# Expert units of 64 slots, two to a tile, in the column halves of TensorE

## The chip, the cores and the metric

The kernel runs on one core of one Trainium2 chip. The metric is the device time of one execution in microseconds (us). One execution of the kernel was profiled; its rows are shown further down.

## The reference

A vision tower of one layer, for 64 images of 64 x 64 x 3. What matters here is its last part, a mixture of experts over T = 64 x 17 = 1088 tokens of width 192, with 8 experts of hidden width 768:

```python
logits = xt @ Ws + bs                       # xt: the layer-normalised tokens, (1088, 192)
probs = jax.nn.softmax(logits, axis=-1)
routes = jnp.argmax(probs, axis=-1)         # one expert for each token
prob_max = jnp.max(probs, axis=-1)
h = gelu(einsum('td,edf->etf', xt, W1) + b1[:, None, :], approximate=False)
y = einsum('etf,efd->etd', h, W2) + b2[:, None, :]
out = take_along_axis(y, routes[None, :, None], axis=0)[0] * prob_max[:, None]
```

The result is added to the tokens. Ahead of it stand the patch embedding and an integer-quantised attention with 12 heads; the change touches neither. All of the expert part is in float32.

## The kernel before

The work is written for each engine by hand as one stream of instructions; streams meet in counting semaphores (`wait_ge(semaphore, value)`, `then_inc`). Nothing plans or reorders them: the order in the text of an engine's block is its order of issue.

Only the chosen expert is computed for a token. The tokens are sorted by expert into slots. Each expert gets a whole number of tiles of 128 slots, so at most `SLOT_TILES` = (1088 + 8 x 127) // 128 = 16 tiles are needed, and all 16 are always computed; empty slots are dropped by the store.

Routing: VectorE works out each token's slot (`dest`, L1206). GpSimd scatters the tokens with their mean, reciprocal deviation and probability to a table `slots` in memory (L415, nine indirect DMAs), and SP's queue reads the slots of tiles 2 to 15 back (L338, L339). Tiles 0 and 1 go another way: VectorE makes 18 one-hot blocks (`to_slot`, L1209), and TensorE multiplies the tokens by them (`fill_slots`, L688); ScalarE copies the result out (L1527). VectorE then makes the table of each tile's expert (`tile_expert`, L1216), from which engines load an expert number into a register when they need it.

The expert loop, for each tile t with k = t % 2 as the buffer:
- VectorE `normalise` (L1226) and `expert_weights` (L1234, L1235), which copies the expert's W1 with its bias row b1 into `w1_tile[k]`;
- TensorE `turn_tokens` (L701), two transposes, and ScalarE `tokens_out` (L1515);
- TensorE `first_product` (L714): W1 is the held (stationary) operand in blocks of 128 columns, the 128 tokens are the moving one, so the hidden activations come out already turned; b1 comes in as a row of the product;
- ScalarE `gelu` (L1522) from PSUM to `h_t[k]`;
- TensorE `second_product` (L725): `h_t` is held, W2 moves, 192 columns, six times;
- VectorE `finish` (L1241, L1246): adds b2, scales by the probability, adds the token; GpSimd `store` (L425) scatters the rows to the output.

TensorE's order in the loop is tokens of t+2, first product of t+1, second product of t. GpSimd, VectorE and ScalarE follow it through semaphores. The weights are loaded near the start (L324 to L328), the fill of the slot table and the rows of b2 after the attention (L331, L333).

Of the kernel before, what the change touches and what calls it, by code (L numbers as in the profile page):

```python
# [7 lines left out]
ALU = mybir.AluOpType  # L8
ACT = mybir.ActivationFunctionType
# [30 lines left out]
def vit_tower(nc, x, cls_tok, tok_w, tok_b, w_qkv, b_qkv, w_proj, b_proj, ws, bs, w1, b1, w2, b2, out):  # L40
# [21 lines left out]
    SLOT_TILES = (T + E * 127) // 128  # L62
    SLOTS = SLOT_TILES * 128
# [5 lines left out]
    with ExitStack() as ctx:  # L69
# [9 lines left out]
        w1_sb = sb("w1_sb", [128, E, 2, F])  # L79
# [57 lines left out]
        xg = part(area_a, 0, [SLOT_TILES, PAYW])  # L137
        o = SLOT_TILES * PAYW
# [3 lines left out]
        o += 512  # L142
        w1_tile = [part(area_a, o + 2 * F * i, [2, F]) for i in range(2)]
        o += 4 * F
# [6 lines left out]
        slot_row = part(area_a, o, [SLOT_TILES], U32)  # L151
        o += SLOT_TILES
        to_slot = [part(area_a, o + NT * 128 * i, [NT, 128]) for i in range(BY_PE)]
        o += BY_PE * NT * 128
        assert o <= RA + RB
        b2_rows = part(area_c, 2304, [E, C])
# [15 lines left out]
        exp_c = cols(1)  # L172

# [23 lines left out]
        lg, ex, hot, rk = (part(area_a, 8000 + NT * E * i, [NT, E]) for i in range(4))  # L197
        hot_b = part(area_a, 8000 + NT * E * 4, [NT, E], BF16)
        te = part(area_a, 8000 + NT * E * 5, [SLOT_TILES, E])
# [7 lines left out]
        te_idx = sb("te_idx", [128, SLOT_TILES])  # L207
        slot_idx = sb("slot_idx", [128, 128])
        tile_expert = sb("tile_expert", [128, SLOT_TILES], I32)
# [3 lines left out]
        def bank_b(b):  # L213
# [4 lines left out]
        w_in, tokw_in, tokb_in, small_in, w1_in, w2_in, b2_in = (sem(n) for n in ("w_in", "tokw_in", "tokb_in", "small_in", "w1_in", "w2_in", "b2_in"))  # L218
# [24 lines left out]
        to_slot_ready, xg0_psum, xg0_ready, rows_ready, xg_ready, xgt_psum, xgt_ready, w1_tile_ready, g1_psum, h_ready, g2_psum, y_b_done, y_done, stored, stored1 = (sem(n) for n in (  # L243
            "to_slot_ready", "xg0_psum", "xg0_ready", "rows_ready", "xg_ready", "xgt_psum", "xgt_ready", "w1_tile_ready", "g1_psum", "h_ready", "g2_psum", "y_b_done", "y_done", "stored", "stored1"))
# [41 lines left out]
        LG0_BANK = 5  # L286
        H0_BANK = (7, 6, 7, 6, 7)
# [22 lines left out]
        def _(sp):  # L310
# [13 lines left out]
            sp.dma_start(w1_sb[0:HALF, :, 0, :], w1[:, 0:HALF, :].rearrange("e d f -> d e f")).then_inc(w1_in, 16)  # L324
# [17 lines left out]
        def _(pool):  # L342
# [85 lines left out]

            for t in range(SLOT_TILES):
                store(t, t % 2)  # L430
            pool.wait_ge(stored, 16 * SLOT_TILES // 2)
            pool.wait_ge(stored1, 16 * SLOT_TILES // 2)

        @block.tensor
# [1132 lines left out]
```

## Time and profile before

| what | value |
|---|---|
| median of 3 runs | 257.36 us (257.26 to 261.19) |
| the profiled execution | 259.98 us |
| its span in the trace | 258.2 us |
| TensorE busy | 195.7 us, 76% |
| VectorE busy | 164.7 us, 64% |
| ScalarE busy | 114.9 us, 44% |
| GpSimd busy | 43.0 us, 17% |

The span runs from the first to the last instruction of the trace. PE is TensorE's multiplying, PEld its loading of the held operand, DVE is VectorE, ACT ScalarE, POOL GpSimd, SP the engine that only issues DMAs. A DVEq row is VectorE's sequencer. The ends of matmuls are modelled, so neighbouring ones overlap in the records: the distance between starts says more than the duration of one.

### The profile page before, as it was taken

Reading aid. Unit: us, or ns where it says so; the run is one execution under the profiler, and the core shown is the slowest. Engines: PE = TensorE matmul, PEld = TensorE weight load, DVE = VectorE, ACT = ScalarE, POOL = GpSimd, SP = SyncE. Lnnn points to the kernel's source line nnn. Section 1 sums busy time; section 2 is a strip of 40 time slices with the busy share of each in tenths; the row PEclk is TensorE's granted clock in tenths of the full one; section 3 lists DMA queues with packets and bytes.
Section 4 is the critical chain, followed back from the end, with each engine's and each line's share of the span. In section 5 each row is a group of like instructions: output and inputs, shape, how many; then the busy total and the mean of one; then the engine's idle time right before and its main releaser. Section 6 shows DMA issues by size and latency. Waiting matters only on the chain.

```text
span 258.2 us, 4515 instructions
## 1 busy us (share of the span) xinstructions
PE 195.7 (76%) x1583; PEld 177.4 (69%) x1584; DVE 164.7 (64%) x434; ACT 114.9 (44%) x158; POOL 43.0 (17%) x64
## 2 busy tenths in 40 slices
PE   3899755969988944287945133988899999999990
PEld 3899742545788944276942033977899999999990
DVE  0287846689879989979587898943244344344221
ACT  1458182575597899997107410005122222222210
POOL 8401021000000000000000003570113113113112
PEclk9999996897955555579555555899999999999998
DMA  7979999920000000000009200125200000000000
GB/s 242 337 213 214 218 228 305 328 83 0 3 0 1 3 0 0 0 3 3 0 3 261 111 0 0 41 80 153 85 3 15 21 15 6 1 15 15 30 8 0
DMA packets 15521, 19.65 MB, mean 76 GB/s; under 512 B 1320, under 2 KB 13289, under 8 KB 15249
## 3 DMA queue, kind: packets, MB, share of 16 engines
q1 hardware_dynamic: 12944, 17.00, 23.9%
q0 software_dynamic: 1184, 1.69, 2.0%
q10 hardware_dynamic: 1376, 0.75, 1.1%
q8 instruction: 10, 0.16, 0.3%
q14 instruction: 7, 0.05, 0.1%
HBM read 16.14 MB, written 4.03 MB: 78 GB/s over the span
## 4 chain that ended last, share of the span: by engine, by line
PE 47%; ACT 20%; DVE 18%; DMA 6%; issue 5%; POOL 3%; DVEq 0%; POOLq 0%; ACTq 0%
PE ps L714 15%; PE ps L725 11%; PE ps L537 7%; PE ps L484 5%; ACT area_d L1432 4%; DMA area_d<-in_L_tok_W_dram 4%; ACT area_a L1419 4%; PE ps L620 3%; ACT area_c L1352 2%; POOL slots L415 2%; DVE area_c L301 2%; DVE small L892 2%; DVE small L893 2%; ACT area_c L1356 2%; DVE area_a L964 2%
## 5 line engine op out<-in xcount | busy, mean ns | idle before, releaser
L714 PE MATMUL ps<-area_a 96*128 96x128 f32 (+1 forms) x384 | 45.7, 274 | 1.2 <-issue 0.7
L714 PEld LDWEIGHTS ps<-area_a 96*128 96x128 f32 (+1 forms) x384 | 44.2, 191 | 1.7 <-issue 1.0
L725 PE MATMUL ps<-w_sb,area_a 128*128 x192 | 33.7, 326 | 0.0
L725 PEld LDWEIGHTS ps<-w_sb,area_a 128*128 128x128 f32 x192 | 30.9, 190 | 0.0
L537 PE MATMUL ps<-area_c,w_t 96*96 96x512 bf16 (+1 forms) x108 | 22.4, 376 | 8.3 <-DVE area_c L886 8.3
L1522 ACT ACTIVATE area_a<-ps 128x768 f32<-128x768 f32 x16 | 13.0, 812 | 35.3 <-PE ps L714 35.3
L425 POOL DMA_INDIRECT out_dram<-area_a x16 | 17.7, 1106 | 61.9 <-DVE area_a L1246 61.9
L1241 DVE TENSOR_TENSOR area_a<-ps,area_c 128x192 f32<-128x192 f32 x16 | 5.7, 357 | 31.0 <-PE ps L725 31.0
L537 PEld LDWEIGHTS ps<-area_c,w_t 96*96 96x96 bf16 x108 | 12.1, 141 | 18.1 <-DVE area_c L886 9.0
L603 PE MATMUL ps<-identb,area_a 96*102 96x96 bf16 x128 | 11.1, 257 | 13.0 <-ACT area_d L1432 10.7
L603 PEld LDWEIGHTS ps<-identb,area_a 96*102 96x102 bf16 x128 | 9.7, 170 | 14.4 <-ACT area_d L1432 11.6
L484 PE MATMUL ps<-area_d,area_a 128*128 128x192 f32 x96 | 17.1, 328 | 0.7 <-DMA area_d<-in_L_tok_W_dram 0.7
L1364 ACT ACTIVATE area_a<-ps,small 96x512 f32<-96x512 f32 (+1 forms) x18 | 10.9, 647 | 11.6 <-PE ps L537 11.6
L400 POOL PARTITION_ALL_REDUCE small<-small x3 | 1.2, 416 | 89.0 <-DVE small L932 89.0
L484 PEld LDWEIGHTS ps<-area_d,area_a 128*128 128x128 f32 x96 | 15.4, 190 | 1.0 <-DVE area_a L775 0.9
L1234 DVE COPY area_a<-w_sb 97x768 f32 x16 | 9.0, 565 | 10.9 <-issue 8.8
L1515 ACT COPY area_a<-ps 96x256 f32<-96x256 f32 x16 | 5.9, 368 | 22.6 <-PE ps L701 22.6
L441 PE MATMUL ps<-ones_b 128*128 128x128 bf16 x124 | 12.4, 288 | 4.3 <-POOL smalli L376 4.3
L585 PE MATMUL ps<-area_c,area_a 96*119 96x102 bf16 x128 | 13.5, 304 | 1.8 <-DVE area_c L301 1.7
L585 PEld LDWEIGHTS ps<-area_c,area_a 96*119 96x119 bf16 x128 | 13.0, 219 | 2.2 <-DVE area_c L301 2.2
L441 PEld LDWEIGHTS ps<-ones_b 128*128 128x128 bf16 x124 | 11.5, 136 | 3.9 <-POOL smalli L376 3.9
L892 DVE TENSOR_REDUCE small<-area_a 96x1 f32<-96x512 f32 (+2 forms) x18 | 11.6, 645 | 2.2 <-ACT area_a L1364 1.7
(230 smaller groups left out, 364.9 us busy)
## 6 DMA issues: line engine op xcount, KB each, us to landing
w_sb<-in_L_ffn_W_dram SPq DMA_DIRECT2D x2, 2304.0 KB
w_sb<-in_L_ffn_W_dram SPq DMA_DIRECT2D x6, 768.0 KB, 11.8
area_a<-in_x_dram SPq DMA_DIRECT2D x2, 1536.0 KB, 10.1
slots<-area_c SPq DMA_DIRECT2D x1, 1568.0 KB, 8.2
area_a<-slots SPq DMA_DIRECT2D x1, 1176.0 KB, 6.2
area_c<-in_L_ffn_b_dram SPq DMA_DIRECT2D x1, 768.0 KB, 8.9
area_d<-in_L_tok_W_dram ACTq DMA_DIRECT2D x1, 576.0 KB, 10.4
area_d<-in_L_attn_w_qkv_dram SPq DMA_DIRECT2D x1, 432.0 KB, 9.5
```

The lines of the kernel that those rows point to most:

```text
L425: pool.indirect_dma_start(out=out_rows, out_offset=bass.IndirectOffsetOnAxis(ap=slot_row[:, t:t + 1], axis=0), in_=y_out[k], in_offset=Non ...
L441: pe.matmul(ps[:, bank, 0:128], ones_b[:, :], ones_b[:, :], start=True, stop=True)
L484: mm = pe.matmul(ps[:, 4 + j % 2, 0:C], x_t[j % 2][:, k, :], tokw_sb[:, k, :], start=k == 0, stop=k == KC - 1)
L537: mm = pe.matmul(ps[0:HALF, bank, col:col + b - a], w_t[:, k, c * HALF:(c + 1) * HALF], x_part[0:HALF, q, k, a:b], start=n == 0, stop=n == 5)
L585: mm = pe.matmul(ps[0:R, G // 2, (G % 2) * 2 * M + g * M:(G % 2) * 2 * M + (g + 1) * M], qmask[0:HALF, g, b, :], k_exp[0:HALF, g, b, :, :] ...
L603: mm = pe.transpose(bank_b(5 + n % 3)[0:M, (b - b0) * HALF:(b - b0 + 1) * HALF], v_exp_t[0:HALF, g, b, :, :], identb[0:HALF, 0:HALF])
L714: mm = pe.matmul(ps[:, 2 * k + f // 3, (f % 3) * 128:(f % 3 + 1) * 128], w1_tile[k][0:p, c, f * 128:(f + 1) * 128], xg_t[k][0:p, c, :], st ...
L725: mm = pe.matmul(ps[:, 4 + k, 0:C], h_t[k][:, f, :], w2_sb[:, bass.ds(e, 1), f, :], start=f == 0, stop=f == FC - 1)
L892: mark(v.tensor_reduce(stat[p, 0, 1 + i:1 + i + n], values, AX.X, ALU.max))
L1364: act.activation(y_sb[h96, c, a:b], ps[h96, bank, col:col + b - a], ACT.Identity, bias=bq_col[h96, c:c + 1], scale=w_scale[h96, c:c + 1]). ...
L1419: return act.activation(out, in_, ACT.Copy, scale=scale)
L1522: act.activation(h_t[k].rearrange("p (a f) t -> p a (f t)", a=2), ps[:, 2 * k:2 * k + 2, 0:FH], ACT.Gelu).then_inc(h_ready, 1)
```

## The change

Each expert now gets a whole number of units of 64 slots. There are at most (1088 + 8 x 63) // 64 = 24 units, taken two at a time in `STEPS` = 12 steps. The two units of a step can have different experts. The even unit's 64 tokens are held in the left 64 columns of TensorE's array and come out in PSUM partitions 0 to 63, the odd unit's in the right half and partitions 64 to 127.

- First product: the tokens are the held operand, the weights move, 384 columns at a time. The 192 inputs are split as 128 + 64. Over the 64 left-over rows there are four products (two units x two halves of F), on the rows 64 to 127 for the one half and 0 to 63 for the other; then four over 128 rows.
- The output has tokens in its partitions. So VectorE adds b1 from a table spread over all partitions (`hidden_bias`), TensorE turns the result with six transposes (`turn_hidden`), and ScalarE takes Gelu of those.
- ScalarE copies the odd unit's weights and the left-over rows of both units into buffers (`first_weights`, `second_weights`); the even unit's are read where they lie, through a register. VectorE's weight copies go.
- b1 is broadcast to 128 partitions by one DMA of SP's queue after the attention.
- The second one-hot block is made after the table of experts; ScalarE loads the Gelu table early; loops are unrolled. In a step, VectorE loads the expert numbers of t+2 and normalises t+3 before the biases of t+1 and the finish of t.

```diff
-    SLOT_TILES = (T + E * 127) // 128
-    SLOTS = SLOT_TILES * 128
+    UNIT = 64
+    UNITS = (T + E * (UNIT - 1)) // UNIT
+    STEPS = -(-UNITS // 2)
+    SLOTS = STEPS * 128
+    REST = C - 128
...
-        w1_sb = sb("w1_sb", [128, E, 2, F])
+        w1_sb = sb("w1_sb", [128, E, F])
+        w1_rest = sb("w1_rest", [128, E, FH])
...
+        b1_rows = part(area_d, 0, [E, F])
...
+        END_ROWS = (slice(REST, 128), slice(0, REST))
+        def unit(u):
+            return slice(u * UNIT, (u + 1) * UNIT)
+        def experts_of(engine, t):
+            _, values = nc.values_load_multi_w_load_instructions(unit_expert[0:1, 2 * t:2 * t + 2], engines=[engine],
+                                                                 min_val=0, max_val=E - 1)
+            return [bass.ds(e, 1) for e in values]
...
-            sp.dma_start(w1_sb[0:HALF, :, 0, :], w1[:, 0:HALF, :].rearrange("e d f -> d e f")).then_inc(w1_in, 16)
-            sp.dma_start(w1_sb[0:HALF, :, 1, :], w1[:, HALF:C, :].rearrange("e d f -> d e f")).then_inc(w1_in, 16)
-            sp.dma_start(w1_sb[HALF:HALF + 1, :, 0, :], b1.unsqueeze(0)).then_inc(w1_in, 16)
+            for a in range(2):
+                half = slice(a * FH, (a + 1) * FH)
+                sp.dma_start(w1_sb[:, :, half], w1[:, a * REST:a * REST + 128, half].rearrange("e d f -> d e f")).then_inc(w1_in, 16)
+                sp.dma_start(w1_rest[END_ROWS[a], :, :],
+                             w1[:, 128 * (1 - a):128 * (1 - a) + REST, half].rearrange("e d f -> d e f")).then_inc(w1_in, 16)
...
+            sp.wait_ge(av_psum, 4)
+            sp.dma_start(b1_rows.rearrange("p e f -> p (e f)"),
+                         b1.rearrange("e f -> (e f)").partition_broadcast(128)).then_inc(b1_in, 16)
...
+            def turn_tokens(t):
                 pe.wait_ge(xg_ready, t + 1)
+                if t >= 1:
                     pe.wait_ge(xgt_ready, t)
+                for a in range(2):
+                    mm = pe.transpose(ps[:, XT_BANK, a * 128:(a + 1) * 128],
+                                      xg_n[t % 2][:, a * REST:a * REST + 128], ident[:, :])
                 mm.then_inc(xgt_psum, 1)
+            even_of = {}
+            def first_product(t):
+                k = t % 2
+                even = even_of[t] = bass.ds(pe.value_load(unit_expert[0:1, 2 * t:2 * t + 1], min_val=0, max_val=E - 1), 1)
                 pe.wait_ge(xgt_ready, t + 1)
+                pe.wait_ge(w1_ends_ready, 2 * t + 2)
+                if t >= 2:
+                    pe.wait_ge(g_ready, 4 * (t - 1))
+                for u in range(2):
+                    for a in range(2):
+                        pe.matmul(ps[unit(u), 2 * k + a, 0:FH], xg_t[k][END_ROWS[a], 1 - a, unit(u)],
+                                  w1_ends[k][END_ROWS[a], u, :], start=True, stop=False)
+                pe.wait_ge(w1_odd_ready, t + 1)
+                for a in range(2):
+                    half = slice(a * FH, (a + 1) * FH)
+                    pe.matmul(ps[unit(0), 2 * k + a, 0:FH], xg_t[k][:, a, unit(0)], w1_sb[:, even, half],
+                              start=False, stop=True)
+                    pe.matmul(ps[unit(1), 2 * k + a, 0:FH], xg_t[k][:, a, unit(1)], w1_odd[k][:, half],
+                              start=False, stop=True).then_inc(g1_psum, 1)
+            def turn_hidden(t):
+                pe.wait_ge(g_ready, 4 * t + 4)
+                if t >= 1:
+                    pe.wait_ge(h_ready, t)
                 for f in range(FC):
+                    mm = pe.transpose(ps[:, HT_BANK + f // 4, f % 4 * 128:(f % 4 + 1) * 128],
+                                      g_sb[t % 2][:, f * 128:(f + 1) * 128], ident[:, :])
+                mm.then_inc(ht_psum, 1)
+            def second_product(t):
+                k = t % 2
+                even = even_of.pop(t)
                 pe.wait_ge(h_ready, t + 1)
+                pe.wait_ge(w2_odd_ready, t + 1)
+                if t >= 1:
+                    pe.wait_ge(y_b_done, 2 * t)
                 for f in range(FC):
+                    pe.matmul(ps[unit(0), Y_BANK, 0:C], h_t[k][:, f, unit(0)], w2_sb[:, even, f, :],
+                              start=f == 0, stop=f == FC - 1)
+                    mm = pe.matmul(ps[unit(1), Y_BANK, 0:C], h_t[k][:, f, unit(1)], w2_odd[k][:, f, :],
                                    start=f == 0, stop=f == FC - 1)
                 mm.then_inc(g2_psum, 1)
+            turn_tokens(0)
             fill_slots(1, range(4, NT))
             pe.wait_ge(table_ready, 1)
+            pe.wait_ge(w1_in, 64)
+            first_product(0)
+            turn_tokens(1)
+            first_product(1)
+            turn_hidden(0)
+            pe.wait_ge(w2_in, 16 * FC)
+            second_product(0)
+            for t in range(1, STEPS):
+                turn_hidden(t)
+                if t == 1:
+                    turn_tokens(2)
+                if t + 2 < STEPS:
+                    turn_tokens(t + 2)
+                if t + 1 < STEPS:
+                    first_product(t + 1)
+                second_product(t)
...
-            for i in range(BY_PE):
+            def one_hot(i):
                 for j in range(NT):
                     v.tensor_scalar(to_slot[i][:, j, :], slot_idx[:, :], 128.0 * i, n9[1][:, j:j + 1], ALU.add,
                                     ALU.is_equal).then_inc(to_slot_ready, 1)
+            one_hot(0)
             then(v.tensor_tensor(ends[:, :], starts[:, :], tiles[:, :], ALU.add))
...
+            v.tensor_scalar(unit_expert[:, :], te_idx[:, :], float(E - 1), None, ALU.min).then_inc(table_ready, 1)
+            one_hot(1)
...
+            def hidden_bias(t):
+                k = t % 2
+                e = experts[t]
+                if t >= 2:
+                    v.wait_ge(ht_psum, t - 1)
+                for a in range(2):
+                    v.wait_ge(g1_psum, 2 * t + a + 1)
+                    for u in range(2):
+                        v.tensor_tensor(g_sb[k][unit(u), a * FH:(a + 1) * FH], ps[unit(u), 2 * k + a, 0:FH],
+                                        b1_rows[unit(u), e[u], a * FH:(a + 1) * FH], ALU.add).then_inc(g_ready, 1)
+            def finish(t):
+                k = t % 2
+                e = experts.pop(t)
                 v.wait_ge(g2_psum, t + 1)
-                v.tensor_tensor(y_b[k], ps[:, 4 + k, 0:C], b2_rows[:, bass.ds(e, 1), :], ALU.add).then_inc(y_b_done, 1)
-                if not isinstance(t, int) or t >= 2:
+                for u in range(2):
+                    v.tensor_tensor(y_b[k][unit(u)], ps[unit(u), Y_BANK, 0:C], b2_rows[unit(u), e[u], :],
+                                    ALU.add).then_inc(y_b_done, 1)
+                if t >= 2:
                     v.wait_ge((stored, stored1)[k], 8 * (t - k))
-                v.wait_ge(y_b_done, t + 1)
-                v.scalar_tensor_tensor(out=y_out[k], in0=y_b[k], scalar=xg[:, bass.ds(t, 1), COL_P:COL_P + 1],
-                                       in1=xg[:, bass.ds(t, 1), 0:C], op0=ALU.mult, op1=ALU.add).then_inc(y_done, 1)
+                v.wait_ge(y_b_done, 2 * t + 2)
+                v.scalar_tensor_tensor(out=y_out[k], in0=y_b[k], scalar=xg[:, t, COL_P:COL_P + 1],
+                                       in1=xg[:, t, 0:C], op0=ALU.mult, op1=ALU.add).then_inc(y_done, 1)
...
             v.wait_ge(table_ready, 1)
+            for t in range(2):
+                experts[t] = experts_of(mybir.EngineType.DVE, t)
             v.wait_ge(xg0_ready, 1)
+            normalise(0)
             v.wait_ge(xg0_ready, 2)
+            normalise(1)
             slot_rows(0, BY_PE)
+            v.wait_ge(b1_in, 16)
+            hidden_bias(0)
+            hidden_bias(1)
+            v.wait_ge(slots_in0, 16)
+            normalise(2)
+            experts[2] = experts_of(mybir.EngineType.DVE, 2)
+            normalise(3)
             v.wait_ge(b2_in, 16)
+            finish(0)
+            for t in range(1, STEPS):
+                if t + 2 < STEPS:
+                    experts[t + 2] = experts_of(mybir.EngineType.DVE, t + 2)
+                if t == 1:
+                    v.wait_ge(slots_in1, 16)
+                    slot_rows(BY_PE, STEPS)
+                if t + 3 < STEPS:
+                    normalise(t + 3)
+                if t + 1 < STEPS:
+                    hidden_bias(t + 1)
+                finish(t)
...
+            act.activation(gelu_seen, magic_c, ACT.Gelu)
...
+                act.activation(h_t[t % 2].rearrange("p f t -> p (f t)"),
+                               ps[:, HT_BANK:HT_BANK + 2, :].rearrange("p b c -> p (b c)")[:, 0:F], ACT.Gelu).then_inc(h_ready, 1)
...
+            def first_weights(t):
+                k = t % 2
+                experts[t] = experts_of(mybir.EngineType.Activation, t)
+                if t >= 2:
+                    act.wait_ge(g1_psum, 2 * (t - 1))
+                for u in range(2):
+                    act.copy(w1_ends[k][:, u, :], w1_rest[:, experts[t][u], :]).then_inc(w1_ends_ready, 1)
+                act.copy(w1_odd[k], w1_sb[:, experts[t][1], :]).then_inc(w1_odd_ready, 1)
+            def second_weights(t):
+                odd = experts.pop(t)[1]
+                if t >= 2:
+                    act.wait_ge(g2_psum, t - 1)
+                act.copy(w2_odd[t % 2], w2_sb[:, odd, :, :]).then_inc(w2_odd_ready, 1)
+            act.wait_ge(table_ready, 1)
+            act.wait_ge(w1_in, 64)
+            first_weights(0)
+            def slots_out(t):
                 act.wait_ge(xg0_psum, t + 1)
                 act.copy(xg[:, t, :], ps[:, 2 + t, 0:PAYW]).then_inc(xg0_ready, 1)
+            slots_out(0)
+            tokens_out(0)
+            slots_out(1)
+            first_weights(1)
+            tokens_out(1)
+            act.wait_ge(w2_in, 16 * FC)
+            second_weights(0)
+            gelu(0)
+            second_weights(1)
+            first_weights(2)
+            for t in range(1, STEPS):
+                gelu(t)
+                if t == 1:
+                    tokens_out(2)
+                if t + 2 < STEPS:
+                    tokens_out(t + 2)
+                    first_weights(t + 2)
+                if t + 1 < STEPS:
+                    second_weights(t + 1)
```

## Rows read from the trace of the kernel before

**Rows 1.** The page: the span, busy times, and lines of the 40 slices.
```profile
span 258.2 us, 4515 instructions
PE 195.7 (76%) x1583; PEld 177.4 (69%) x1584; DVE 164.7 (64%) x434; ACT 114.9 (44%) x158; POOL 43.0 (17%) x64
...
PE   3899755969988944287945133988899999999990
...
DVE  0287846689879989979587898943244344344221
ACT  1458182575597899997107410005122222222210
...
PEclk9999996897955555579555555899999999999998
DMA  7979999920000000000009200125200000000000
```

**Rows 2.** The chain that ended last, in order of time: start, us, what.
```profile
184.95 1.95 PE ps L725 x12
186.90 0.22 PE ps L701 x2
187.12 2.68 PE ps L714 x24
...
247.79 3.92 PE ps L725 x24
251.85 0.37 DVE area_a L1241
```

**Rows 3.** Timeline of the embedding stage: start, us, engine, line.
```profile
15.83 0.74 PEld L472 LDWEIGHTS ps<-ident,area_c 128*128 128x128 f32 x6
```

**Rows 4.** Groups of instructions by line and shape, ScalarE: busy, mean ns.
```profile
L1522 ACT ACTIVATE area_a<-ps 128x768 f32<-128x768 f32 x16 | 13.0, 812 | 35.3 <-PE ps L714 35.3
...
L1515 ACT COPY area_a<-ps 96x256 f32<-96x256 f32 x16 | 5.9, 368 | 22.6 <-PE ps L701 22.6
L1305 ACT COPY area_c<-area_a 128x768 f32<-128x768 f32 x6 | 4.9, 834 | 2.5 <-DMA area_a<-in_x_dram 2.5
```

**Rows 5.** The chain again: VectorE's sequencer ahead of weight copy and finish.
```profile
179.37 0.19 DVEq L1233
...
179.91 0.31 DVEq L1239
```

**Rows 6.** Groups of instructions by line and shape, VectorE.
```profile
L1246 DVE SCALAR_TENSOR_TENSOR area_a<-area_a 128x192 f32<-128x192 f32 x16 | 6.7, 418 | 3.1 <-DVE area_a L1241 2.6
L1241 DVE TENSOR_TENSOR area_a<-ps,area_c 128x192 f32<-128x192 f32 x16 | 5.7, 357 | 31.0 <-PE ps L725 31.0
...
L1226 DVE TENSOR_SCALAR area_a<-area_a 128x192 f32 x10 | 3.8, 376 | 0.0
...
L1077 DVE TENSOR_TENSOR area_a<-area_a,row_sum 119x408 f32<-119x408 f32 x1 | 0.6, 582 | 0.0
```

**Rows 7.** Timeline from the one-hot blocks to the first product.
```profile
162.09 3.84 DVE L1209 TENSOR_SCALAR area_a<-slot_idx,n 128x128 f32<-128x128 f32 x18
...
166.69 0.17 DVE L1216 TENSOR_SCALAR tile_expert<-te_idx 128x16 int32<-128x16 f32 x1
166.79 0.32 ACT L1527 COPY area_a<-ps 128x196 f32<-128x196 f32 x1 [8.17 <-PE ps L688]
...
168.34 2.02 PE L688 MATMUL ps<-pay,area_a 128*128 128x196 f32 x10
...
171.08 1.13 PE L714 MATMUL ps<-area_a 97*128 97x128 f32 x8 [0.72 <-issue]
```

**Rows 8.** The chain: slots 2 and 3 come back from memory.
```profile
176.53 2.47 DMA area_a<-slots
```

**Rows 9.** Stretches of time: PE, PEld, DVE, ACT, POOL busy, then PEclk, DMA share, GB/s.
```profile
140.00:144.00 4.00, 2.73 (x10) 1.33 (x8) 3.56 (x9) 3.65 (x6) 0.00 (x0) 0.50 1.01 285
144.00:150.00 6.00, 0.90 (x17) 0.91 (x18) 5.29 (x15) 1.91 (x3) 0.35 (x1) 0.50 0.03 12
```

**Rows 10.** The page's costliest groups: the first product, busy and mean ns.
```profile
L714 PE MATMUL ps<-area_a 96*128 96x128 f32 (+1 forms) x384 | 45.7, 274 | 1.2 <-issue 0.7
```

More of the change, by code:

```diff
@@ L141, in vit_tower @@
         xg_t = [part(area_a, o + 256 * i, [2, 128]) for i in range(2)]
-        o += 512
-        w1_tile = [part(area_a, o + 2 * F * i, [2, F]) for i in range(2)]
-        o += 4 * F
+        o += 2 * 256
+        g_sb = [part(area_a, o + F * i, [F]) for i in range(2)]
+        o += 2 * F
         h_t = [part(area_a, o + F * i, [FC, 128]) for i in range(2)]
@@ L150, in vit_tower @@
         o += 2 * C
-        slot_row = part(area_a, o, [SLOT_TILES], U32)
-        o += SLOT_TILES
+        slot_row = part(area_a, o, [STEPS], U32)
+        o += STEPS
         to_slot = [part(area_a, o + NT * 128 * i, [NT, 128]) for i in range(BY_PE)]
         o += BY_PE * NT * 128
+        ROUTING = o
+        o += 5 * NT * E + 2 * STEPS * E
+        w1_odd = [part(area_a, o + F * i, [F]) for i in range(2)]
+        o += 2 * F
+        w1_ends = [part(area_a, o + F * i, [2, FH]) for i in range(2)]
+        o += 2 * F
         assert o <= RA + RB
+        w2_odd = [part(area_c, FC * C * i, [FC, C]) for i in range(2)]
+        b1_rows = part(area_d, 0, [E, F])
         b2_rows = part(area_c, 2304, [E, C])
@@ L427, in store @@
                                         oob_is_err=False).then_inc((stored, stored1)[k], 16)
-            for t in range(SLOT_TILES):
+            for t in range(STEPS):
                 store(t, t % 2)
-            pool.wait_ge(stored, 16 * SLOT_TILES // 2)
-            pool.wait_ge(stored1, 16 * SLOT_TILES // 2)
+            pool.wait_ge(stored, 16 * (STEPS // 2))
+            pool.wait_ge(stored1, 16 * (STEPS // 2))
         @block.tensor
@@ L1525, in _, with gelu @@
-            for t in range(BY_PE):
+                if t >= 2:
+                    act.wait_ge(g1_psum, 2 * (t - 1))
+                act.copy(xg_t[t % 2].rearrange("p c t -> p (c t)"), ps[:, XT_BANK, 0:256]).then_inc(xgt_ready, 1)
+            def gelu(t):
+                act.wait_ge(ht_psum, t + 1)
+                if t >= 2:
+                    act.wait_ge(g2_psum, t - 1)
+                act.activation(h_t[t % 2].rearrange("p f t -> p (f t)"),
+                               ps[:, HT_BANK:HT_BANK + 2, :].rearrange("p b c -> p (b c)")[:, 0:F], ACT.Gelu).then_inc(h_ready, 1)
```

152 lines of the change are left out of this document (30 added, 122 removed).

## The prediction

> **What bounds the kernel now.** I read the page first. The span is 258.2 us and the profiled execution took 259.98, the median of the runs shown is 257.36; I work out a difference in the profiled span and take it off the median, as 1.8 us around the span is touched by nothing here. The slices say where to look: TensorE is in the nines for the last third, at the full clock level (nines, 2.4 GHz), while VectorE is at 4 and ScalarE at 2 tenths, and DMA is at nothing [rows 1]. The chain of waits then shows what that third is: a strict repetition, with nothing but TensorE on it. Per tile of 128 slots it is 1.95 us of L725 (second product), 0.22 us of L701 (turning tokens) and 2.68 us of L714 (first product), 4.85 us in all [rows 2]. Sixteen tiles of it are 77.6 us, 30% of the span. The chain ends with product 2 at 251.71, VectorE's finish and the last store. So the end is TensorE time in the expert loop, and other engines matter there only if they come to need more than TensorE does in a step.
>
> **What a record costs.** Every float32 product is two records. L714 needs 2.68/24 = 0.112 us for one of 128 moving columns, L725 1.95/12 = 0.1625 us for one of 192, or 0.846 ns a column [rows 2]. Weight loads are hidden, since the rows follow each other at this pace. A record of 384 columns is then 384 x 0.846 = 0.325 us. A float32 transpose is one record: six in 0.74 us [rows 3].
>
> **The loop after the change.** Routing to units of 64 leaves 24 units in 12 steps in place of 16 tiles. That is the gain: four times 4.85 us. Against it, each step is longer:
> - First product: the 64 token columns become the held operand and the 384-wide weight halves the moving one. There are 4 products over 64 rows and 4 over 128, 16 records of 0.325 us: 5.20 us if one runs at a time.
> - Second product: 12 products of 64 held columns, 24 records of 0.1625: 3.90 us one at a time.
> - New: the hidden activations must be turned, 6 transposes, 0.74 us. Turning tokens stays 0.22.
>
> One at a time this is 10.06 us a step, 120.7 us for 12, far over 77.6. All depends on whether the two column halves work at once. No row of this trace has two products in different halves, so the factor lies between 1 and 2, and the price of a step between 10.06 and 5.51 (the halves alone; less if the quarters of the first four products also run four at a time). I take overlap, but with a limit that the code's order sets. The two records of one product go to the same half and can't overlap each other. The odd half's product is issued after both records of the even half's. If products start in program order, the odd one's first record can start only beside the even one's second; every product then adds one record's time, and one more is left at the end of a run. First product: (8+1) x 0.325 = 2.92. Second: (12+1) x 0.1625 = 2.11. With 0.74 and 0.22 a step is 5.99, say 6.0 us. I choose it because the only reason against overlap would be one that nothing here shows, and the only reason against the full factor is visible in the order of the code. By the Trainium skill (TensorE: Matmul & The Clock Gate, Part 3, Packing small matmuls) tiles of the array overlap, with starts about 4 ns apart, and it gives 2.38 as the measured gain for three column tiles; it also says that matmuls start and end strictly in program order. No row here shows either; by the 4 ns alone a step would be 5.5 us or less, which is rival 3 below.
>
> **Who else could bound a step.** ScalarE: Gelu 0.81, tokens out 0.37, then new copies of weights from SBUF. A copy of 768 columns is 0.834; by (812-368)/512 = 0.87 ns a column, 384 columns are 0.50 and 1152 are 1.17 [rows 4]. Two ends 1.00, the odd first weights 0.83, the odd second weights 1.17, two loads of expert numbers at 0.19 to 0.31 each, say 0.5 [rows 5]: 4.7, with some 0.1 for each of six handovers 5.2 to 5.3 us. Under 6.0, not by much. VectorE: loses two weight copies; gains four bias additions of 64 x 384. Between 192 columns at 0.357 and 408 at 0.582 [rows 6] one is 0.56: 2.2. Finishing has two additions of 0.36, some 0.2 of wait (3.1/16) and 0.42; normalising is 0.38 [rows 6]; loads 0.5: 4.4 us. It hides, if in time: the biases of step t+1 can start when the first half of its hidden columns is ready, 0.65 us before the product's end, and last 2.2, so they end some 1.7 us after it with 0.1 of handover; the second product covers 2.11 us. Margin 0.4 us; if that cover goes, the transposes wait by the shortage. Loading expert numbers and normalising stand ahead of the biases, so neither is behind the wait for the product. Behind that wait (g1_psum) on VectorE stand only the four biases and the finish of the step before, and the finish is needed by TensorE only one second product later. Gelu's 0.81 plus 0.2 is under the tokens and first product of the next step (3.1). Register loads on TensorE sit behind transposes of 0.96 us; free, as they were, since the chain shows none.
>
> **Ahead of the loop.** The one-hots are split: nine of eighteen in 3.84 us [rows 7] take 1.92, so the table of experts, ready at 166.86 now, is ready about 1.7 us sooner, say at 165.2 (it has 192 elements in place of 128). ScalarE now copies the first step's weights before it copies slots out: 165.2 + 0.5 + 1.83 = 167.5, where slots 0 were copied at 166.79 [rows 7]: 0.8 us late. It costs nearly nothing, because TensorE's rest of the filling ends at about 170.9 and tokens out no longer waits for slots 1; first product at 171.0, as now (171.08). Then, by hand: product 1 of step 0 to 174.0; the weights of step 1 are copied by 173.9 and its tokens out at 174.7, so 174.8 to 177.7; hidden turned to 178.5; Gelu; second product 179.5 to 181.6; turned 182.35; Gelu 183.25, tokens 2 and 3 one after the other, as they share a bank, to 183.9; product 1 of step 2 to 186.9 and product 2 of step 1 to 189.0. The slots from memory arrive at 179.0, as now [rows 8], in time for normalising. The kernel before is at the same point at 186.90. So 2.1 us are lost in the ramp, since two long steps replace two short ones. The Gelu table load moves ahead of the loop, into idle time of ScalarE.
>
> The new broadcast of b1 (3 MB to 128 partitions) is on SP's queue behind the fill and b2, ahead of the slot loads. DMA works at about 285 GB/s at 140 to 144 and then is idle (0.03) from 144 to 150 [rows 9]; 3 MB need some 11 us from there, so it lands at about 155, against a need at 173; it is over before the scatters, which wait for `dest`, made just ahead of the one-hots (162.09) [rows 7]. Nothing. Issuing it holds only SP's queue, which has nothing else until the slots are read at 176.53 [rows 8]. The weights' own loads change shape (half-length rows) under the first 50 us, wanted at 165. Nothing.
>
> **Sum.** 189.0, nine steps of 6.0 (54.0), less 0.2 for the step without tokens, plus the last step, where Gelu is bare: 0.74 + 1.0 + 2.11 = 3.9. Product 2 ends at 246.7 instead of 251.7, 5.0 sooner. One more addition in the last finish gives back 0.4. Net -4.6: span 253.6, and on the median 252.8. Equal time is at a step of (251.7 - 189.0 + 0.2 - 3.9 - 0.4)/9 = 6.5 us. The forecast is therefore a small difference of two large terms: 0.1 us in the step is 0.9 us.
>
> **Rivals.**
> 1. *The halves do not overlap* (slower; the change does not do what it says). The step is 10.06; step 1 ends at 199.4, then 90.5 - 0.2 + 5.65 + 0.4: 295.8 against 251.7, +44, some 301 us. It decides as soon as the factor of overlap is under about 1.65 (products of 9.1/1.65 = 5.5 us and 0.96: the 6.5 of above). For: float32 products are double records, and no row shows halves at work together. Against: each half has its own held operand, columns and PSUM partitions.
> 2. *The array empties whenever its division changes.* One step goes from whole to quarters, to halves, and back. A record lasts 0.274 [rows 10] at a pace of 0.112, so one emptying bares 0.16; three are 0.49, and the record left over at the end of the quarters is added: (5+5) x 0.325 + 2.11 + 0.96 + 0.49 = 6.8 us. Ramp +1.8, nine steps +7.3: 262. If the quarters then also run singly, three records more, it is 274. By the Trainium skill (TensorEngine Tiling (Array Packing), Key Properties), changing the tiling mode drains TensorE; the chain here has no such change to test it on, and the rule speaks against this very order of shapes.
> 3. *Full overlap, out of order, quarters by four.* Product 1 is 6 x 0.325 = 1.95, product 2 1.95, a step of 4.9 on TensorE; then ScalarE's 5.2 binds. Ramp -3.2, nine steps -7.2: about 242; with ScalarE or handovers at 5.7, 247.
> 4. *Something arrives late* (b1, weights on ScalarE, code that is now unrolled): the nearest idle stretch of that sort is the 2 to 3 us of the ramp; 255 to 260.
>
> **Chances.** Ordered overlap 0.38 (a step of 5.7 to 6.3: 250 to 255.4); rival 3 0.17; rival 2 0.24 (260 to 274, mostly near 262); rival 1 0.15; rival 4 0.06. The range leaves out rival 1, and the outermost of 2 and 3: 243 to 269. The likeliest case's own range is 250 to 255.4. Two per cent, about what a measurement of this kernel can tell from no change, is 5.1 us: faster than 252.2 are rival 3 and half of the likeliest case (0.36); up to 262.5 the other half, rival 4 and half of rival 2 (0.34); slower 0.30.
>
> **What would show it.** In the profile after: a first product of 16 records in 2.9 us (5.2: rival 1; 3.2 and more, with holes around L-lines of different shape: rival 2; 2.0: rival 3); a second product in 2.1; transposes at 0.12 each with no idle time ahead of them that VectorE's biases release; ScalarE busy near 4.7 us a step and never the releaser of TensorE; the clock row still at nines. I am wrong first of all in the overlap, where no row helps; next in the margin of the biases.

## The result and the profile after

The changed kernel took 248.25 us (247.66 to 249.88, 4 runs), the kernel before 258.92 beside it; the ratio is 0.961, 95% interval 0.952 to 0.969. Measured again later (e11 below) the ratio was 0.941, 0.935 to 0.948. The change gains 4 to 6%. The forecast was 252.8, range 243 to 269: right way and inside, but the gain beside the kernel before is 10.7 us where 4.6 was forecast, and 248.25 lies below the 250 to 255.4 of the likeliest case. The step of the loop was put at 6.0 us and is 5.3. The overlap is that of rival 3, to which I gave 0.17.

The page after, against [rows 1]: the same lines.

```profile
span 246.3 us, 4419 instructions
PE 180.6 (73%) x1551; PEld 138.2 (56%) x1551; DVE 175.0 (71%) x447; ACT 141.6 (58%) x199; POOL 36.8 (15%) x60
...
PE   3699962978997974438795423099779999999970
DVE  0378847759959998997958799983645777766641
ACT  2448364296569599999710733204666776677610
PEclk9999995597985555558955555569999999999997
```

TensorE is still in the nines in the last third, at the full clock level. VectorE rose there from 4 to 7 tenths and ScalarE from 2 to 6: the work that the change moves to them is real, and hidden. The chain of waits after, over one step (it answers [rows 2]; start, us, what):

```profile
214.63 0.88 PE ps L763 x6
215.72 0.81 PE ps L748 x8
216.53 0.47 PE ps L753
217.00 0.32 PE ps L753
217.32 0.32 PE ps L753
217.64 0.32 PE ps L753
...
219.93 0.88 PE ps L763 x6
```

From L763 (hidden activations turned) to the next L763 it is 5.30 us. L763 with the tokens' two transposes takes 1.09, the quarters (L748) 0.81, the 128-row products (L753, with the odd half's L755 beside them) 1.43, and from there to the next L763 it is 1.97 for the second product. (The chain counts a record to its modelled end. By starts the second product's first record stands 2.13 us ahead of the next L763; twelve records of 0.1625 are 1.95, so there is a lag of 0.17 to 0.18.) That the halves work at once is plain from the timeline of TensorE, a few rows of one step (L753 and L775 are the even half, L755 and L777 the odd one):

```profile
211.15 0.54 PE L753 MATMUL ps<-w_sb,area_a 128*64 x1
211.16 0.54 PE L755 MATMUL ps<-area_a 128*64 128x384 f32 x1
211.52 0.49 PE L753 MATMUL ps<-w_sb,area_a 128*64 x1
211.53 0.49 PE L755 MATMUL ps<-area_a 128*64 128x384 f32 x1
...
212.66 0.33 PE L777 MATMUL ps<-area_c,area_a 128*64 128x192 f32 x1
212.82 0.33 PE L775 MATMUL ps<-w_sb,area_a 128*64 x1
```

The two halves' records start 0.00 to 0.01 us apart, every 0.325 us (0.16 in the second product): the pace of a record alone, two at a time, first record with first record. In the program both records of an even product stand ahead of the odd one.

**A measure for what follows.** Ahead of the loop the runs differ by chance: the slot numbers (`dest`, a CAST on VectorE) were made at 162.01 before, at 162.37 after, and at 159.2 to 164.9 in the other profiled runs, in code that is the same in all as far as there. So I compare the time from the start of that CAST to the end of the span. Before it is 258.2 - 162.01 = 96.2 us, after 246.3 - 162.37 = 83.9: 12.3 us less, in the stretch that was changed.

### The profile page after: what moved, and what is told of

Read it like the earlier page. It is cut to its first block, busy times and chain, and to the rows that moved or that the text cites. A ratio compares the mean times of both kernels' runs of the same rounds, so it can differ in the third digit from the quotient of the medians.

```text
span 246.3 us, 4419 instructions
## 1 busy us (share of the span) xinstructions
PE 180.6 (73%) x1551; PEld 138.2 (56%) x1551; DVE 175.0 (71%) x447; ACT 141.6 (58%) x199; POOL 36.8 (15%) x60
## 4 chain that ended last, share of the span: by engine, by line
PE 47%; ACT 23%; DVE 19%; DMA 4%; issue 4%; ACTq 1%; POOL 1%; DVEq 0%; POOLq 0%
PE ps L775 9%; PE ps L570 8%; PE ps L753 6%; PE ps L517 6%; ACT area_d L1481 4%; DMA area_d<-in_L_tok_W_dram 4%; PE ps L763 4%; ACT area_a L1468 4%; PE ps L748 4%; PE ps L653 3%; ACT area_c L1401 2%; DVE area_c L329 2%; DVE small L941 2%; DVE small L942 2%; ACT area_c L1405 2%
## 5 line engine op out<-in xcount | busy, mean ns | idle before, releaser
L1288 DVE TENSOR_TENSOR area_a<-ps,area_d 64x384 f32<-64x384 f32 x48 | 26.7, 555 | 10.0 <-PE ps L755 8.8
L775 PE MATMUL ps<-w_sb,area_a 128*64 x144 | 25.5, 327 | 2.0 <-issue 1.1
L777 PE MATMUL ps<-area_c,area_a 128*64 128x192 f32 x144 | 25.5, 327 | 0.0
L775 PEld LDWEIGHTS ps<-w_sb,area_a 128*64 128x64 f32 x144 | 19.6, 137 | 8.2 <-issue 6.1
L1572 ACT ACTIVATE area_a<-ps 128x768 f32<-128x768 f32 x12 | 9.7, 810 | 18.1 <-PE ps L763 18.1
L458 POOL DMA_INDIRECT out_dram<-area_a x12 | 11.7, 972 | 56.2 <-DVE area_a L1303 56.2
L777 PEld LDWEIGHTS ps<-area_c,area_a 128*64 128x64 f32 x144 | 19.6, 137 | 0.0
L755 PE MATMUL ps<-area_a 128*64 128x384 f32 x48 | 18.1, 499 | 0.0
L753 PE MATMUL ps<-w_sb,area_a 128*64 x48 | 18.1, 499 | 0.0
L1583 ACT COPY area_a<-w_rest 128x384 f32 x24 | 11.1, 509 | 9.7 <-issue 9.7
L1590 ACT COPY area_c<-w_sb 128x1152 f32 x12 | 13.8, 1148 | 0.0
## 6 DMA issues: line engine op xcount, KB each, us to landing
area_d<-in_L_ffn_b_dram SPq DMA_DIRECT2D x1, 3072.0 KB, 14.7
```

Source lines behind the costliest of these rows:

```text
L458: pool.indirect_dma_start(out=out_rows, out_offset=bass.IndirectOffsetOnAxis(ap=slot_row[:, t:t + 1], axis=0), in_=y_out[k], in_offset=Non ...
L753: pe.matmul(ps[unit(0), 2 * k + a, 0:FH], xg_t[k][:, a, unit(0)], w1_sb[:, even, half], start=False, stop=True)
L755: pe.matmul(ps[unit(1), 2 * k + a, 0:FH], xg_t[k][:, a, unit(1)], w1_odd[k][:, half], start=False, stop=True).then_inc(g1_psum, 1)
L775: pe.matmul(ps[unit(0), Y_BANK, 0:C], h_t[k][:, f, unit(0)], w2_sb[:, even, f, :], start=f == 0, stop=f == FC - 1)
L777: mm = pe.matmul(ps[unit(1), Y_BANK, 0:C], h_t[k][:, f, unit(1)], w2_odd[k][:, f, :], start=f == 0, stop=f == FC - 1)
L1288: v.tensor_tensor(g_sb[k][unit(u), a * FH:(a + 1) * FH], ps[unit(u), 2 * k + a, 0:FH], b1_rows[unit(u), e[u], a * FH:(a + 1) * FH], ALU.ad ...
```

## The experiments

All edits are to the changed kernel; e11 is that kernel unaltered, e12 the kernel before. "From the slots" is the measure above, 83.9 us for the changed kernel.

### e1: half by half

```diff
                 for a in range(2):
                     half = slice(a * FH, (a + 1) * FH)
                     pe.matmul(ps[unit(0), 2 * k + a, 0:FH], xg_t[k][:, a, unit(0)], w1_sb[:, even, half], ...)
+                for a in range(2):
+                    half = slice(a * FH, (a + 1) * FH)
                     pe.matmul(ps[unit(1), 2 * k + a, 0:FH], xg_t[k][:, a, unit(1)], w1_odd[k][:, half], ...)
...
                 for f in range(FC):
                     pe.matmul(ps[unit(0), Y_BANK, 0:C], h_t[k][:, f, unit(0)], w2_sb[:, even, f, :], ...)
+                for f in range(FC):
                     mm = pe.matmul(ps[unit(1), Y_BANK, 0:C], h_t[k][:, f, unit(1)], w2_odd[k][:, f, :], ...)
```

> The changed kernel with its 128-row first products and its second products issued half by half (all of the even unit, then all of the odd unit) in place of alternately. Program order (the step of the prediction): each half then runs almost alone, the four 128-row products take 7 records of 0.325 us (2.3 us for 1.3) and the twelve second products 23 records of 0.1625 us (3.7 us for 1.95), a step grows from 5.30 to about 8.0 us and the kernel by some 30 us. Free half (TensorE starts a record as soon as its half is free, whatever stands between in the program): the step stays at 5.3 us and the time within 1 us. A limited look-ahead would lie between, nearer to program order the shorter it is.

263.51 us, from the slots 99.3, a step of 6.57: between 5.3 and 8.0, 1.27 more than 5.30. TensorE's rows of one second product (even L777, odd L780):

```profile
193.68 1.63 PE L777 MATMUL ps<-w_sb,area_a 128*64 x9
194.98 0.38 PE L780 MATMUL ps<-area_c,area_a 128*64 128x192 f32 x1
195.14 0.33 PE L777 MATMUL ps<-w_sb,area_a 128*64 x1
...
195.52 1.63 PE L780 MATMUL ps<-area_c,area_a 128*64 128x192 f32 x9
```

The odd half begins at 194.98, 1.30 us after the even one: eight records, four products. So it starts with the fifth even product, while the sixth waits ahead of it, and then runs beside it. The first product's two and two lost nothing. TensorE does look ahead, but in this run it did not look past two waiting products or more.

### e8 and e9: groups of two and of three

Only the second product, in place of strict alternation:

```diff
-                for f in range(FC):
+                for f0 in range(0, FC, 2):            # e9: 3
+                    for f in range(f0, f0 + 2):
                         pe.matmul(ps[unit(0), ...)     # even
+                    for f in range(f0, f0 + 2):
                         mm = pe.matmul(ps[unit(1), ...) # odd
```

> The changed kernel with the second product issued in groups: two products of the even unit, two of the odd one, and so on. Issued six and six, the odd half began when the fifth even product began, with one more even product still waiting ahead of it. If TensorE looks past one waiting product (the one in flight, one waiting, then the one it takes), groups of two cost nothing: the step stays at 5.30 us. If it must be the very next product, each of the three groups costs 0.325 us at its start only, and the step is at least 5.6 us.

> The same in groups of three. If TensorE looks past one waiting product, the odd half starts when the second even product starts, 0.325 us late, and the lag is carried to the end: the second product takes 7 x 0.325 = 2.28 us in place of 1.95 and the step 5.6 us. If it looks past two, nothing changes, and the late start seen with six and six would have another cause.

Each was executed once (248.66 and 248.52 us), so these are readings of one profile each. Groups of two: 84.0 us from the slots, a step of 5.30 to 5.31. Groups of three: 87.4 us, a step of 5.60. The starts of the second product for groups of two (even L776, odd L779), then for groups of three, with the chain over one step:

```profile
201.97 0.33 PE L776 MATMUL ps<-w_sb,area_a 128*64 x1
201.98 0.38 PE L779 MATMUL ps<-area_c,area_a 128*64 128x192 f32 x1
...
205.54 0.65 PE L776 MATMUL ps<-w_sb,area_a 128*64 x3
205.87 0.38 PE L779 MATMUL ps<-area_c,area_a 128*64 128x192 f32 x1
...
202.44 0.81 PE ps L763 x6
203.46 0.81 PE ps L748 x8
...
208.03 0.81 PE ps L763 x6
```

In groups of three the odd half starts 0.33 us late and stays so. All three numbers (0.01, 0.33 and e1's 1.30 us) fit one rule, in this kernel: TensorE takes a product for a free half if it stands no more than one waiting product behind the one in flight. What the chip does to this end is not shown: a search ahead in one queue, and a queue of each half that is filled in the order of the program and holds one waiting product, would give the same starts. What it may look past when something other than a product waits was not tried.

### e2: the quarters twice

```diff
-                for u in range(2):
-                    for a in range(2): pe.matmul(... start=True, stop=False)
+                for n, u in ((0, 0), (0, 1), (1, 0), (1, 1)):
+                    for a in range(2): pe.matmul(... start=n == 0, stop=False)
```

> The changed kernel with the four products on quarters of the array issued twice in every step (the left-over 64 rows are counted twice in the result), nothing else changed. Four at a time: the second set costs 2 records of 0.325 us, 0.65 us a step, so the stretch of L748 grows from 0.81 to about 1.46 us and the 0.16 us over 0.65 is the price of the change of shape; the kernel grows by about 7.8 us. Two at a time: 1.3 us a step, 15.6 us, and no price of a change. One at a time: 2.6 us a step.

256.34 us, 91.5 us from the slots (+7.6). One step of the chain:

```profile
190.26 0.87 PE ps L763 x6
191.36 1.45 PE ps L748 x16
...
196.21 0.87 PE ps L763 x6
```

A step is 5.95, 0.65 more, and L748 goes from 0.81 to 1.45. Four products cost two records: the quarters run four at a time, and 0.16 us of the 0.81 does not repeat with the work. This 0.16 is not one change of shape. The starts of the records in the changed kernel tell where it lies:

```profile
209.32 0.33 PE L763 MATMUL ps<-ident,area_a 128*128 128x128 f32 x1
209.49 0.71 PE L763 MATMUL ps<-ident,area_a 128*128 128x128 f32 x5
...
210.14 0.27 PE L733 MATMUL ps<-ident,area_a 128*128 128x128 f32 x1
210.34 0.88 PE L748 MATMUL ps<-area_a 64*64 64x384 f32 x8
...
210.72 0.50 PE L748 MATMUL ps<-area_a 64*64 64x384 f32 x4
```

The transposes start every 0.109 us. From the last of them to the first quarter record it is 0.20, 0.09 over that pace; from the first to the second record of the quarters 0.37, 0.05 over 0.32; from there to the first record on halves (211.15, above) 0.43, 0.11 over; to the next one (211.52) 0.37, 0.05 over. So whole to quarters costs 0.14 us and quarters to halves 0.16. In the kernel before, where no shape changes in a step, the starts go on at 0.11 from L701 to L714 and on into L725.

### e5: 16 steps

```diff
-    STEPS = -(-UNITS // 2)
+    STEPS = -(-UNITS // 2) + 4
```

> The changed kernel made to run 16 steps in place of 12 (the added four hold only empty slots). If the gain is that four times a step is saved at a step of 5.3 us against 4.85 before, 16 steps take 4 x 5.3 = 21 us more than 12 and end some 10 us later than the kernel before, about 268 us: the halves alone lose, the number of steps wins. If the new form of a step were itself the gain, it would stay under the kernel before.

269.22 us, ratio to the kernel before 1.033 (1.017 to 1.049); 105.6 us from the slots, 9.4 more than before and 21.7 more than with 12 steps. Step for step the new form is slower (5.30 against 4.85); all of the gain is four steps fewer.

### e7: ScalarE copies once more

```diff
+                act.copy(w2_spare[t % 2], w2_sb[:, odd, :, :])
                 act.copy(w2_odd[t % 2], w2_sb[:, odd, :, :]).then_inc(w2_odd_ready, 1)
```

> The changed kernel with ScalarE copying the odd unit's second weights twice in each step, 1.15 us more of ScalarE a step (the first copy goes to an unused buffer). If ScalarE has the 1.3 us of slack that it shows ahead of Gelu, the step stays at 5.3 us and the kernel within 1 us. If ScalarE is the second bound at 5.2 us a step, as the prediction summed it up, the step goes to about 6.3 us and the kernel grows by some 10 us.

250.34 us, 85.7 from the slots. The steady step is 5.30 as before (L764 at 205.70, 211.00): ScalarE had room for 1.15 us. The 1.8 us come from one place, the first step of the loop. ScalarE is on the path there, but that makes only 0.3 us: the first product of step 2 starts 183.93 - 162.16 = 21.77 us after the slots, against 21.47. The rest is the clock. Here are the chain and the stretch:

```profile
183.93 1.40 PE ps L749 x8
185.34 0.83 PE ps L754
186.17 0.63 PE ps L754
...
185.00:190.00 5.00, 5.00 (x38) 2.77 (x35) 2.22 (x4) 3.44 (x5) 0.00 (x0) 0.74 0.00 0
```

Records of 384 columns take 0.63 there in place of 0.32: half the clock. The granted clock is 0.91 over 180 to 185, where TensorE was busy 3.27 of 5 us, and 0.74 over 185 to 190. The first product of that step takes 3.93 us in place of 2.29, 1.64 more. This is one profile; that the added copies brought the loss of clock about is not shown.

### e3: turning by half, and e4: the biases first

```diff
 # e3, turn_hidden
-                pe.wait_ge(g_ready, 4 * t + 4)
+                pe.wait_ge(g_ready, 4 * t + 2)
                 for f in range(FC):
+                    if f == FC // 2:
+                        pe.wait_ge(g_ready, 4 * t + 4)
 # e4, VectorE's step
+                if t + 1 < STEPS: hidden_bias(t + 1)
                 if t + 2 < STEPS: experts[t + 2] = experts_of(DVE, t + 2)
                 if t + 3 < STEPS: normalise(t + 3)
-                if t + 1 < STEPS: hidden_bias(t + 1)
                 finish(t)
```

> The changed kernel with the hidden activations turned in two parts: the first three transposes wait only for the two biases of the first half of the hidden columns, the other three for all four. The transposes start 0.17 us after the last record of the second product. If VectorE's biases hold them (they end 0.06 us before), the step goes from 5.30 to about 5.13 us and the kernel is 1.5 to 2 us faster. If it is the array emptying between halves and the whole, the step stays at 5.30 and the time the same.

> The changed kernel with the named part of the change undone on VectorE: in a step the biases of t+1 come first, then the loading of expert numbers and the normalising, then the finish. If that order matters as the trace lets expect: the biases can't start sooner, as they wait for the product, normalising of t+3 ends about 1.1 us after the biases and the turning of its tokens waits 0.3 to 0.5 us a step, 3 to 5 us in all. If it does not matter, the time is within 1 us.

In the changed kernel the four biases and the transposes behind them stand so:

```profile
206.95 2.32 DVE L1288 TENSOR_TENSOR area_a<-ps,area_d 64x384 f32<-64x384 f32 x4 [0.38 <-PE ps L755]
...
209.32 0.64 PEld L763 LDWEIGHTS ps<-ident,area_a 128*128 128x128 f32 x6 [0.36 <-DVE area_a L1288]
```

e3: 248.11 us, a step of 5.22, 83.1 from the slots. So of the lag of 0.17 us 0.08 was the wait for the biases, and 0.09 to 0.10 is left when that wait goes, as e3's rows show (even half L777, transposes L765):

```profile
210.18 0.33 PE L777 MATMUL ps<-w_sb,area_a 128*64 x1
...
210.44 0.44 PE L765 MATMUL ps<-ident,area_a 128*128 128x128 f32 x2
```

This is the third change of shape, halves to whole: 0.10 over the pace of 0.16 here, and 0.06 more behind the first transpose (209.32 to 209.49 in the changed kernel, where the pace is 0.109). e4: 248.64 us, a step of 5.44, 85.4 from the slots. One step of it:

```profile
221.22 2.32 DVE L1288 TENSOR_TENSOR area_a<-ps,area_d 64x384 f32<-64x384 f32 x4 [1.41 <-PE ps L755]
223.57 0.38 DVE L1276 TENSOR_SCALAR area_a<-area_a 128x192 f32<-128x192 f32 x1
...
224.30 0.38 PE L733 MATMUL ps<-ident,area_a 128*128 128x128 f32 x2
...
224.75 0.88 PE ps L748 x8
```

Normalising follows the biases at once, so the loads of expert numbers, which I had put at 0.5 us between them, took no time there. And the tokens' turning is not late: the transposes of L763 start at 223.59 in this step, so L733 follows 0.71 us later, as in the changed kernel (209.32 and 210.03). What is late is the next first product: L748 starts 0.45 us after L733 and not 0.31. That is the 0.14 us a step, where 0.3 to 0.5 was expected; what holds it is not shown. VectorE's order, the part of the change named last, is worth that, about 1.5 us in all. Both run times are within the spread of the changed kernel's; the verdicts rest on the rows.

### e6 and e10: another first step

```diff
 # TensorE
-                turn_hidden(t)
                 if t == 1: turn_tokens(2)
-                if t + 2 < STEPS: turn_tokens(t + 2)
+                turn_hidden(t)
+                if 1 < t < STEPS - 2: turn_tokens(t + 2)
                 if t + 1 < STEPS: first_product(t + 1)
+                if t == 1: turn_tokens(3)
 # ScalarE
-                gelu(t)
                 if t == 1: tokens_out(2)
+                gelu(t)
```

> The changed kernel with another order in the first step of the loop only: TensorE turns the tokens of step 2 before the hidden activations of step 1 and those of step 3 after the first product of step 2, and ScalarE moves the tokens of step 2 out before the Gelu of step 1. The chain shows 2.0 us from the end of the transposes of step 1 (181.8) to the first product of step 2 (183.84) through two copies of tokens by ScalarE. If that chain sets the start of the steady loop, the kernel is 1.5 to 2 us faster. If another wait lies behind it (slots from memory at 179.0, weights of step 2 on ScalarE until 181.1), it gains under 0.5 us.

e6 took 246.09 us (244.25 to 249.11); its profiled execution is the slowest of its four, with slots 2 and 3 ready for VectorE 1.8 us later after the CAST than in the changed kernel, which hides the gain in its trace. So it was put together with e3's edit and measured anew beside the changed kernel:

> The changed kernel with the new order of the first loop step (tokens of step 2 turned before the hidden activations of step 1) and the turning of hidden activations in two parts, together. From the two single runs: 1 to 2 us in the ramp and 0.05 us in each step, 1.5 to 2.5 us less than the changed kernel on the same chip, some 246 us. If the two waits hide each other, no more than 1 us.

> The changed kernel itself, unaltered, as the measure for the run beside it: 248 us, ratio to the kernel before 0.95 to 0.96. If its gain over the kernel before were partly chance of the first runs, the ratio would come out nearer to 1.

e10: 246.05 us (245.58 to 247.45, 6 runs), ratio to before 0.937 (0.933 to 0.942). e11: 248.44 (245.44 to 250.20, 6 runs), 0.941 (0.935 to 0.948). The medians are 2.4 us apart but the intervals overlap. The chain of e10:

```profile
181.15 0.66 PE ps L765 x6
181.80 0.81 PE ps L748 x8
```

The first product of step 2 starts 181.80 - 162.25 = 19.55 us after the slots, against 183.84 - 162.37 = 21.47: 1.9 us sooner. By median (with e6) and from the slots (81.8) e10 is the fastest of all kernels here, though its runs alone don't settle it against the changed kernel.

### e12: the kernel before, profiled again

> The kernel before, unaltered, profiled once more: its median was 257.4 and 258.9 us in the first runs and 262 to 263 us beside the experiments, while the changed kernel stayed at 248.2 to 248.5. If the spread lies ahead of the expert loop (the slot numbers were ready between 159.2 and 164.4 us in the profiled runs of the changed code, which is the same there), the distance from the slot numbers to the end is again 96.2 us here and a step of the loop 4.85 us. If the loop itself runs slower at times, the step is longer than 4.85 us, and part of the measured gain is that.

262.71 us (257.03 to 264.90). The profiled execution took 264.9, span 263.0; it serves to see what varies. `dest` was made at 164.87, 2.9 us later than in the first profile, and the rest took 98.1 us, 1.9 more. The chain shows where:

```profile
184.97 0.42 PE ps L701 x2
185.40 3.95 PE ps L714 x24
189.34 2.32 PE ps L725 x12
...
191.88 2.68 PE ps L714 x24
...
180.00:185.00 5.00, 2.63 (x17) 2.08 (x16) 2.38 (x6) 1.18 (x2) 0.00 (x0) 1.00 0.94 268
185.00:190.00 5.00, 5.00 (x29) 5.00 (x30) 0.46 (x2) 0.90 (x2) 0.98 (x1) 0.66 0.07 19
```

TensorE was busy 2.63 of 5 us while slots came from memory, and then ran one tile at half the clock: 3.95 + 2.32 in place of 2.68 + 1.95, 1.64 us. In the first profile the same idle stretch (1.96 us ahead of L701) did not cost the clock. All later tiles take 4.85 in both.

## Why the prediction was right, and where it missed

- **What bounds it; records; the count of steps.** Right. 0.325 and 0.1625 us are what the records take; a transpose takes 0.109 by the starts, where 0.12 was used. e5 shows that the gain is the four steps.
- **Overlap of the halves.** Right that there is one; it could not be had from the trace of before.
- **"If products start in program order, the odd one's first record can start only beside the even one's second"**: this is the step that failed. The order of the code does limit TensorE, but only beyond one waiting product (e1, e8, e9). With the code alternating, the two halves start together, the quarters run four at a time (e2), and there is no left-over record: the odd product does not wait until both records of the even one have started. First product 2.24 with its changes of shape, not 2.92; second 1.96, not 2.11. The records alone are 6 x 0.325 + 12 x 0.1625 = 3.9 us where 5.03 was summed, 1.13 too much, and transposes were 0.09 too much. Against that the sum had nothing for the changes of shape (0.46) and for the transposes' wait for the biases (0.08). So a step is 5.30, not 6.0; that the number came no further off is luck, as a second error ran the other way: nine of them are 47.6 us, not 53.8, or 6.2 of the 7.3 us by which the loop ended sooner than forecast (from the slots to the last finish 89.8 before and 239.89 - 162.37 = 77.5 after, 12.3 less, for 5.0 forecast).
- **Rival 2, emptying.** It is there, and at its price: 0.14 us for whole to quarters, 0.16 for quarters to halves and 0.16 for halves to whole (e2, e3), 0.46 us of each step, where three emptyings of 0.16 were 0.49. What the rival had wrong was the rest: the record left over at the end of the quarters, and the ordered overlap that it kept. The drain at a change of tiling mode, which the Trainium skill names (TensorEngine Tiling (Array Packing), Key Properties), agrees with these 0.14 to 0.16 us. That the array empties is still an inference from the starts: the 0.05 us behind a first record also shows in e8 and e9 where no shape changes (L779, 0.38 in place of 0.33), so that part may have another cause.
- **Rival 3** is the mechanism that happened, but its price was 242 to 247: it left emptying out, which makes TensorE's step 5.22 and not 4.9, and let ScalarE bind at 5.2 or more. ScalarE does not (e7).
- **VectorE's margin.** I had 0.4 us, taken from a second product of 2.11. At 1.96 it is nearly gone, and the transposes are held by 0.08 us (e3).
- **Ramp.** Forecast 2.1 us lost at the end of product 2 of step 1. Measured from the slots it is 188.1 - 162.37 = 25.7 against 186.90 - 162.01 = 24.9, 0.8 lost: 1.2 of the 7.3 us. Shorter products gave the rest back. ScalarE's copies ahead of slots 0 moved their copying to 168.32, 1.2 us later from the slots, and cost nothing at the first product (171.32), as forecast. The last step, 4.1 us, was put at 3.9.
- **Chances.** By their own terms the likeliest case's second half, rival 4 and half of rival 2 are 0.19 + 0.06 + 0.12 = 0.37, and slower is 0.27; 0.34 and 0.30 stand there.
- **b1.** Landed 14.7 us after issue at 137.0, so by 152, before it was needed. Nothing, as forecast.
- **Not foreseen:** the kernel before lost the clock after its wait for slots in one of its two profiles (e12). In the two profiles taken of the changed kernel unaltered the clock held there. That the change also protects it is not shown, and e7, the changed kernel with more copies, lost it at the same place; how much of the difference between ratios of 0.961 and 0.941 it is stays open, as does why the attention's time varies from run to run.

## What to carry to other kernels

In this kernel two column halves of TensorE double the rate of float32 products with 64 held columns, if the code alternates between the halves or keeps groups to two. Check the pace of starts, not the busy time, and price each change of shape: three of them took 0.46 us of a 5.30 us step. A layout that makes each step dearer can still win by needing fewer steps: here 9% more per step, 25% fewer steps. Compare loops from a common event near their start when the stretch ahead of them varies by more than the effect sought.

## What the hardware showed that was not expected

- A float32 product's two records do not block the other half: the first records of both halves start within 0.01 us.
- The look-ahead for a free half passes one waiting product: 0 us lost with groups of two, 0.33 with three, 1.30 with six.
- Changes of shape, counted by starts, cost 0.14 us (whole to quarters), 0.16 (quarters to halves) and 0.16 (halves to whole) more than their records.
- The clock fell to its lower level, 1.2 GHz, for part of a stretch (0.66 and 0.74 granted over 5 us, 384-column records at 0.63 us and not 0.32) after or within stretches in which TensorE was busy 2.63 and 3.27 of 5 us; the first profile of the kernel before has the same 1.96 us of idle time ahead of L701 and kept the full clock.
